# Scores on 64 rows, an earlier first norm and another order in the hierarchical part of a two-layer kernel

**Trace summary.** The page is one execution under the profiler, slowest core; times in us unless marked ns, Lnnn a source line. Parts: engine busy times, 40 slices in busy tenths (PEclk is TensorE's granted clock), DMA queues, the critical chain, the costliest instruction groups (busy, mean ns, idle before and its releaser), DMA issues.

```text
span 1018.0 us, 22840 instructions
## 1 busy us (share of the span) xinstructions
PE 892.7 (88%) x9320; PEld 544.2 (53%) x9368; DVE 554.2 (54%) x1533; ACT 464.7 (46%) x842; POOL 171.2 (17%) x327
## 2 busy tenths in 40 slices
PE   4388689899999979899999989889999998989787
PEld 2145356556554656557454646646554555656554
DVE  4372326664684535673776344665668253665344
ACT  1145266544336457653325556654314646645221
POOL 3000253201000145300000133500000025410000
PEclk9799589999999999999999999999999999999799
DMA  7400010000400020000400010000220011000000
GB/s 270 127 2 18 9 36 3 3 2 13 52 1 2 1 70 3 3 2 2 63 1 2 2 48 24 3 2 2 38 26 2 2 31 31 3 2 2 0 1 11
DMA packets 22744, 23.30 MB, mean 23 GB/s; under 512 B 5233, under 2 KB 21489, under 8 KB 22129
## 3 DMA queue, kind: packets, MB, share of 16 engines
q1 hardware_dynamic: 20192, 19.42, 8.6%
q10 hardware_dynamic: 2448, 2.43, 0.8%
HBM read 9.26 MB, written 1.05 MB: 10 GB/s over the span
## 4 chain that ended last, share of the span: by engine, by line
PE 54%; POOL 13%; issue 13%; DVE 12%; ACT 3%; DMA 2%; ACTq 1%; SPq 0%; POOLq 0%; DVEq 0%
PE psum L1619 10%; PE psum L1529 8%; PE psum L1495 6%; DVE maxima L1229 5%; PE psum L1514 5%; PE psum L1632 4%; PE psum L1568 3%; POOL s L826 3%; PE psum L1517 2%; POOL kT L806 2%; POOL rot L806 2%; POOL probs L806 2%; POOL qT L806 2%; DVE wide L1327 2%; PE psum L1498 2%
## 5 line engine op out<-in xcount | busy, mean ns | idle before, releaser
L1229 DVE TENSOR_REDUCE maxima<-psum 128x1 f32<-128x128 f32 (+3 forms) x512 | 230.1, 484 | 98.9 <-PE psum L1498 97.4
L896 ACT ACTIVATE probs<-psum 128x1024 f32<-128x1024 f32 (+3 forms) x256 | 174.0, 705 | 164.9 <-PE psum L1517 163.7
L1495 PE MATMUL psum<-ks,qs 128*128 128x128 bf16 (+3 forms) x512 | 146.9, 311 | 36.1 <-DVE maxima L1229 15.0
L1619 PE MATMUL psum<-hT,w_w 128*128 128x512 f32 x256 | 124.8, 611 | 3.8 <-DVE wide L1327 3.4
L1514 PE MATMUL psum<-qs,ks 128*128 128x256 bf16 (+3 forms) x512 | 109.9, 300 | 8.0 <-ACT probs L896 3.4
L1495 PEld LDWEIGHTS psum<-ks,qs 128*128 128x128 bf16 x512 | 49.5, 98 | 118.8 <-DVE maxima L1229 74.8
L1498 PE MATMUL psum<-hidden,ident_b 128*128 128x128 bf16 x512 | 109.3, 222 | 0.0
L1529 PE MATMUL psum<-probs,v_aug 128*12 128x512 f32 (+3 forms) x1024 | 93.1, 436 | 0.0
L1051 ACT ACTIVATE a_bd<-sT 32x256 f32<-32x256 f32 x192 | 78.7, 410 | 2.1
L743 POOL TENSOR_TENSOR var_eps<-mv,w_eps 128x4 f32<-128x4 f32 x8 | 1.6, 203 | 463.2 <-DVE mv L1171 463.2
L1762 PE MATMUL psum<-xn1T,w_qkv 128*128 128x512 f32 x128 | 73.7, 686 | 5.0 <-DVE x L1143 3.9
(11 more groups left out here) (153 smaller groups left out, 1233.7 us busy)
## 6 DMA issues: line engine op xcount, KB each, us to landing
w_w<-in_w SPq DMA_DIRECT2D x3, 1024.0 KB, 9.6
qs<-parts SPq DMA_DIRECT2D x48, 64.0 KB
ks<-parts SPq DMA_DIRECT2D x36, 64.0 KB
w_qkv<-in_qkv SPq DMA_DIRECT2D x1, 1536.0 KB, 6.9
qs<-parts SPq DMA_DIRECT2D x48, 32.0 KB
ks<-parts SPq DMA_DIRECT2D x48, 32.0 KB
x_sb<-in_x SPq DMA_DIRECT2D x4, 256.0 KB, 3.5
qs<-m_hi SPq DMA_DIRECT2D x64, 2.0 KB
```

Source lines behind the costliest of these rows:

```text
L896: act.activation(probs[:, n % P_RING, :, 0:width], psum[:, k:k + R, 0:width], ACT.Exp, scale=(1.0 / HD0, 1.0 / HD1 ** 0.5)[a])\
L1229: dve.tensor_reduce(maxima[:, g % 2, at:at + 1], s, AX.X, ALU.max)\
L1495: pe.matmul(psum[:, k, 0:(t + 1) * P], qs[:, C * r + c, t * P:(t + 1) * P], ks[:, c, 0:(t + 1) * P], start=True, stop=True)
L1619: ins = pe.matmul(psum[:, k + i, :], w[("w1", "w3")[i]][:, e, fc * P:(fc + 1) * P], hT[:, :], start=True, stop=True)
```

**Old kernel.**

| | before |
|---|---|
| time, median of 3 runs (range) | 1017.32 us (1016.02 to 1018.58) |
| profiled execution, its own time | 1020.44 us |
| its span | 1018.0 us |
| TensorE busy | 892.7 us (88%) |
| VectorE busy | 554.2 us (54%) |
| ScalarE busy | 464.7 us (46%) |
| GpSimd busy | 171.2 us (17%) |
| chain that ended last | TensorE 54%, GpSimd 13%, issue 13%, VectorE 12% |
| L1495 score product for a maximum, x512 | mean 311 ns |
| L1229 maximum, x512 | mean 484 ns |
| L1514 score product of a step, x512 | mean 300 ns |
| L1517 its mask, x512 | mean 219 ns |
| L896 exponential of a step, x256 | mean 705 ns |

**Reference program.**

```python
# block 0: causal attention, 16 heads of 8, beside a gated feed-forward part
scores = jnp.einsum('bhqd,bhkd->bhqk', q, k) * SCALE + add_mask
attn = jax.nn.softmax(scores, axis=-1)
...
h = jax.nn.silu(gate) * up
...
# block 1: hierarchical attention, 16 heads of 64: q, k, v pooled by pairs over 4 levels
q = q.reshape(q.shape[0], -1, 2, DIM_HEAD).mean(2)
k = k.reshape(k.shape[0], -1, 2, DIM_HEAD).mean(2)
v = v.reshape(v.shape[0], -1, 2, DIM_HEAD).sum(2)
...
S = S - S.max(-1, keepdims=True)
A = jnp.exp(S)
y = jnp.einsum('bnij,bnjd->bnid', A, v1b)
...
out = Ysum / (Asum + EPS)[..., None]
...
# block 1 beside it: causal attention, 16 heads of 4, then 8 experts of which 2 count
scores = jnp.einsum('bhqd,bhkd->bhqk', q, k) / jnp.sqrt(jnp.float32(HD))
attn = jax.nn.softmax(scores, axis=-1)
...
y = jnp.einsum('ted,te->td', y_e, gate)
```

**Modification.**

- The scores beside the steps, and those of the steps, run over the 64 rows of their own head parity, and neighbouring ones use different halves. Each mask becomes two products on 64 rows. The 32 maxima ahead of the steps keep 128 rows.
- The maxima of each attention take another order (parities alternate); beside the first attention's first 12 steps there are one and two in turn, in place of two.
- After the maxima of the first attention its scores turn over three pairs of banks in place of two.
- The first batch's norm waits for three small arrays only; the other early weights are cast behind it, and the late ones are loaded by ScalarE's queue once the stacks are filled.
- In the hierarchical part the pooled queries of a group are made before its first unit, the keys after its first; the add of the output's bias comes behind the second unit. One value projection, the first two steps of the second attention and the sums of the denominators are worked earlier.
- ScalarE, not VectorE, spreads the reciprocal sums.

```diff
-MT_AT = 6
-TURN = (0, 3, 1, 2)
+
+
+def mt_at(a, g):
+    return 4 if a == 0 and g == G - 1 else 6
+
+
+TURN = ((0, 3, 1, 2), (3, 0, 2, 1))
+
+
+def place_of(i):
+
+    r, k = i % R, i // R
+    return r, k // T, TURN[r][k % T]
 LAG = 3
 MAXIMA = G * SOFT
 PAIRS = G * STEPS
 
 
-AHEAD, BESIDE_FROM = (2 * SOFT, 2 * SOFT), (0, 0)
+AHEAD = (2 * SOFT, 2 * SOFT)
+BESIDE_SHARE = ((1, 2) * 6 + (2,) * 7, (2,) * 16)
...
+def st_place(a, n):
+
+    from_here = last_turn(0) + 1
+    if a == 0 and n >= from_here:
+        return (2, 0, 1)[(n - from_here) % 3] if from_here % 2 == 0 else (2, 1, 0)[(n - from_here) % 3]
+    return ST_PLACES[n % len(ST_PLACES)]
...
-ENDINGS = {2: ("asum",), 14: ("widen",)}
+ENDINGS = {}
+WIDEN = (6, 10, 18, 22)
+IN_FRONT = 2
...
-    return (values[:2], values[2:] + ahead[:2], ahead[2:])[r]
+    return (values[:2] if g else values[1:2], values[2:] + ahead[:2], ahead[2:])[r]
+
+
+FRONT = [("hv", 0, 0)]
...
-            sp.wait_ge(in_first[0], 16 * len(FIRST))
-            for name in REST:
-                sp.dma_start(w[name][:], dram[name]).then_inc(in_rest[0], 16)
...
+                def base():
+                    pool.wait_ge(*nth(xn1_done, b, T))
+                    pool.wait_ge(*nth(out_done, b, 0))
+                    pool.tensor_tensor(x1[:, :, :], x_sb[:, :, :],
+                                       w["b_out"][:, :].unsqueeze(1).to_broadcast([P, T, D]), ALU.add)\
+                        .then_inc(base_done[0], 1)
...
+                pair_sums(0, 0)
                 for u in range(UNITS):
                     pool.wait_ge(*nth(hmax_done, b, u + 1))
                     pool.tensor_tensor(s32[:, u % 2, :, :], s32[:, u % 2, :, :],
                                        hmx[:, u % 2, :].unsqueeze(2).to_broadcast([P, 2 * GH, 32]),
                                        ALU.subtract).then_inc(hsub_done[0], 1)
-                    if u % 3 < 2:
-                        pair_sums(u // 3, u % 3)
+                    if u % 3 == 0:
+                        pair_sums(u // 3, 1)
+                    elif u % 3 == 2 and u + 1 < UNITS:
+                        pair_sums(u // 3 + 1, 0)
+                    if u == 1:
+                        base()
...
+            for name in NORM:
+                act.dma_start(w[name][:], dram[name]).then_inc(in_norm[0], 16)
...
+                    if a == 1 and step in WIDEN:
+                        widen(b, WIDEN.index(step))
...
+            def widen(b, t):
+
+                if t >= 2:
+                    act.wait_ge(*fill(b, "spread", t - 2, 1))
+                else:
+                    act.wait_ge(*nth(arc_done, b, 1))
+                act.activation(rc_wide[:, t % 2, :, :], a_rc[:, 1, t, :].unsqueeze(2).to_broadcast([P, H, HDH]),
+                               ACT.Copy).then_inc(wide_rc[0], 1)
...
+                if not moe:
+                    act.wait_ge(*nth(stack_in[0], b, 16 * STACK_DMAS[0]))
+                    for name in REST:
+                        act.dma_start(w[name][:], dram[name]).then_inc(in_rest[0], 16)
...
+                    if u == UNITS + 1:
+                        attention(b, 1, range(IN_FRONT))
...
-            dve.wait_ge(in_first[0], 16 * len(FIRST))
-            dve.tensor_copy(ident_b[:, :], w["ident"][:, :]).then_inc(setup_dve[0], 1)
-            for name in ("gate", "up", "down"):
-                dve.tensor_copy(w_f[name][:, :], w_int[name]).then_inc(setup_dve[0], 1)
-            dve.wait_ge(setup_pool[0], SETUP_POOL)
...
+            def weights():
+
+                dve.wait_ge(in_first[0], 16 * len(FIRST))
+                dve.tensor_copy(ident_b[:, :], w["ident"][:, :]).then_inc(setup_dve[0], 1)
+                dve.wait_ge(setup_pool[0], 5)
+                for r, half in itertools.product(range(R), range(2)):
+                    rows = slice(SLOT * r, SLOT * r + SLOT)
+                    dve.tensor_copy(ident_h[rows, half, SLOT * half:SLOT * half + SLOT], w["ident"][rows, rows])\
+                        .then_inc(setup_dve[0], 1)
+                for name in ("gate", "up", "down"):
+                    dve.tensor_copy(w_f[name][:, :], w_int[name]).then_inc(setup_dve[0], 1)
+
             def junction(b, after):
                 if not b:
                     stats0(after)
                     norm0(after)
+                    weights()
...
+                ending(b, "asum")
...
-            def scores_q(b, a, g, i):
-
-                r, cc, t = i // (SOFT // R), i // T % (GH // R), TURN[i % T]
+            def scores_q(b, a, g, i, beside):
+
+                r, cc, t = place_of(i)
                 c = g * GH // R + cc
                 k = product(b, "smax", a, g, i)
-                pe.matmul(psum[:, k, 0:(t + 1) * P], qs[:, C * r + c, t * P:(t + 1) * P],
-                          ks[:, c, 0:(t + 1) * P], start=True, stop=True)
-
-                pe.matmul(psum[:, k, t * P:(t + 1) * P], ident_b[:, :], hidden[:, 0, :], start=False, stop=True,
-                          skip_group_check=True).then_inc(*ends(b, "smax", a, g, i))
+                rows = slice(SLOT * r, SLOT * r + SLOT) if beside else slice(0, P)
+                pe.matmul(psum[:, k, 0:(t + 1) * P], qs[rows, C * r + c, t * P:(t + 1) * P],
+                          ks[rows, c, 0:(t + 1) * P], start=True, stop=True)
+                if not beside:
+                    pe.matmul(psum[:, k, t * P:(t + 1) * P], ident_b[:, :], hidden[:, :], start=False, stop=True,
+                              skip_group_check=True).then_inc(*ends(b, "smax", a, g, i))
+                    return
+                for half in range(2):
+                    n = t * P + SLOT * half
+                    ins = pe.matmul(psum[:, k, n:(t + 1) * P], ident_h[rows, half, :],
+                                    hidden_h[rows, 0, half, SLOT * half:P], start=False, stop=(half == 1),
+                                    skip_group_check=True)
+                ins.then_inc(*ends(b, "smax", a, g, i))
...
                 for r in range(R):
-                    pe.matmul(psum[:, k + r, 0:N - kb * P], ks[:, c, kb * P:(kb + 1) * P],
-                              qs[:, C * r + c, kb * P:N], start=True, stop=True)
-                for r in range(R):
-                    ins = pe.matmul(psum[:, k + r, 0:P], ident_b[:, :], hidden[:, 1, :], start=False, stop=True,
-                                    skip_group_check=True)
+                    rows = slice(SLOT * r, SLOT * r + SLOT)
+                    pe.matmul(psum[:, k + r, 0:N - kb * P], ks[rows, c, kb * P:(kb + 1) * P],
+                              qs[rows, C * r + c, kb * P:N], start=True, stop=True)
+                for half in range(2):
+                    n = SLOT * (half + 1)
+                    for r in range(R):
+                        rows = slice(SLOT * r, SLOT * r + SLOT)
+                        ins = pe.matmul(psum[:, k + r, 0:n], ident_h[rows, half, :], hidden_h[rows, 1, half, 0:n],
+                                        start=False, stop=(half == 1), skip_group_check=True)
...
-            pe.wait_ge(in_first[0], 16 * len(FIRST))
-            pe.wait_ge(setup_pool[0], SETUP_POOL)
-            pe.wait_ge(setup_dve[0], SETUP_DVE)
+            pe.wait_ge(in_norm[0], 16 * len(NORM))
...
+                    if u == UNITS + 1:
+                        for n in range(IN_FRONT):
+                            scores_k(b, 1, 0, n)
+                        ending(b, "asum")
...
+NORM = ["eps", "neg_half", "ident"]
+FIRST = ["qk0", "v0", "gate", "up", "rope0", "o0", "down", "bo"]
+REST = [k for k in RESIDENT if k not in NORM + FIRST]
```

More of the change, by code:

```diff
@@ L30 @@
+import itertools
 from contextlib import ExitStack
@@ L165, in maximum_beside @@
 def maximum_beside(a, n):
-    k = R * (n - BESIDE_FROM[a]) + AHEAD[a]
-    return [k + i for i in range(R) if AHEAD[a] <= k + i < MAXIMA]
+    k = AHEAD[a] + sum(BESIDE_SHARE[a][:n])
+    return list(range(k, k + BESIDE_SHARE[a][n])) if n < len(BESIDE_SHARE[a]) else []
 def places_beside(a, n):
@@ L177, in last_turn @@
 def last_turn(a):
-    return BESIDE_FROM[a] + (MAXIMA - AHEAD[a]) // R + 1
+    return len(BESIDE_SHARE[a]) + 1
 def weighed_first(u):
@@ L269, in maxima @@
         use(BANK + smax_bank(a, n), "smax", a, g, i)
-        if g and i == MT_AT:
+        if g and i == mt_at(a, g):
             use(BANK + mt_bank(a, g - 1), "mT", a, g - 1)
@@ L278, in attention @@
                 maxima(a, k)
-            if g < G:
-                use(ST_PLACES[n % len(ST_PLACES)], "st", a, g, i)
+            if g < G and n >= (0, IN_FRONT)[a]:
+                use(st_place(a, n), "st", a, g, i)
             for k in between:
@@ L353, in rest @@
         for key in projections(0):
+            use(2, *key)
+        for key in FRONT:
             use(3, *key)
@@ L359, in rest @@
                 maxima(1, n)
+            if u == UNITS + 1:
+                for n in range(IN_FRONT):
+                    use(st_place(1, n), "st", 1, 0, n)
+                ending("asum")
```

(96 more changed lines are left out.)

**Outcome.** Run time stayed within half a per cent, down by 0.46%.

| | before | after |
|---|---|---|
| time, median (range) of 20 runs | 1018.10 us (1016.02 to 1020.29) | 1011.92 us (1007.49 to 1023.45) |
| ratio to before | | 0.9954, 95% interval 0.9933 to 0.9974 |
| profiled execution, its own time | 1020.44 us | 1011.33 us |
| its span, mean granted clock | 1018.0 us, 0.963 | 1009.5 us, 0.937 |
| TensorE busy | 892.7 us | 871.7 us |

By the ratio the kernel is 0.5% faster, where 6% was forecast. The ratio goes by the fast runs (three of the changed kernel's 20, from 1022.6 us up, are slow) and lies nearer to the ratio of the means than to that of the medians, 0.9939. TensorE's clock has two levels in the records, 1.2 and 2.4 GHz; a mean of 0.963 over 1018.0 us is (1 - 0.963) x 2 x 1018.0 = 75 us at the lower one, a mean of 0.937 over 1009.5 us is 127 us.

What follows compares the result with a forecast made beforehand. The prediction took mostly TensorE to bound both attentions, GpSimd's pair sums the hierarchical part and weight loads the start. Its terms, 30, 28 and 7 us, made 65: 1017 - 65 = 952, stated as 955 us, range 930 to 986.

Steps and rivals of the forecast that it cites:

- 30 us for 64 rows in 256 steps: Attention steps: 64-row products overlap in array halves, TensorE loses up to 51 us; 30 us counted, third bank pair included.
- 28 us in the hierarchical part: Hierarchical part: earlier query sums end TensorE's work sooner and the bias add leaves the start; 7 us a batch.
- 7 us in the first batch: Start: norm about 4 us earlier, stack transfer freed of weight loads, loads now meeting the maxima's rows; 7 us together.
- Most of the 8.41 us goes: First batch's start: most of the 8.41 us the stack's transfer took among the weight loads was to vanish.
- The rival for slower: Attention steps: halves don't overlap, four more matmuls a step cost 61 us against 35 gained; 1043 us, chance of slower 0.04.

**Why the prediction was wrong.**

The forecast was 955 us, 62 us less than the 1017 measured before, in a range of 930 to 986; 1012 us came out, 6 us less. The direction was right and the size wrong by ten times; what gain there is comes from the hierarchical part.

The main cause: the change makes its gain in the hierarchical part and gives most of it back in the first attention. GpSimd's new order is worth 26 us (1019.8 us without it, 993.7 with it, the first attention's maxima at two beside a step in both). Spreading these maxima, one and two beside a step in place of two, costs 18 us (1011.9 us with it, 993.7 without it). The forecast didn't price that line at all. The step that failed by most is a term that it did price: 30 us for the scores on 64 rows and the third pair of banks, where the 64 rows measured 3.3.

The forecast added 30, 28 (hierarchical part) and 7 (start) to 65 us. If the parts add, the runs give 26 for GpSimd's order, 3 for the 64 rows and -18 for the pace; with 6 measured in all, about -5 us is left for the start and for the other pieces (the third pair of banks, the value projection, two steps and the sums worked earlier, ScalarE's spreading), most of which no run took alone. So of the 59 us between 65 and 6, 27 lie in the 64-row term, 18 in the pace, 12 in the start and those pieces and 2 in the hierarchical part. With the pace and GpSimd's order both as before and all else of the change in, the kernel took 1019.8 us, and the kernel before, run beside it, 1019.4.

- *Not priced: fewer maxima per step.* It looked like relief for VectorE. But the turned maxima of a group are negated, sent by four small transfers and needed by the next group's first step. In the chain 5.4 us passed from the maxima around the turn to the waiting products, and a step takes about 1.3 us, so the turn has to be four to five steps ahead. At two a step the maxima of the second to fourth group are turned in time; at one and a half they aren't. TensorE waited 19.4 us for `qs<-m_lo` (the landing of the second part of the negated maxima) in 13 places, 4.4 us in one place with two a step again. The first attentions of the four batches took 153 us and 135 us. What of this is the clock's wasn't measured apart: 30 us of those 153 were at 1.2 GHz, and 12 of the 135.
- *Missed: 30 us for 64 rows in 256 steps.* The forecast counted 0.20 us of TensorE in each step, 51 us, of which 30 would be left. The overlap came as counted: two products of 384 columns take 0.34 us and not 0.49, the half masks 0.25 us. What was mis-sized is how much of it reaches the time. With two maxima beside a step in both, 64 rows against 128 are worth 3.3 us in all (993.7 and 997.0). A busy share of TensorE near 100% was read as its being the bound, yet a record holds its latency. In the second batch's first 16 steps the 64-row form took 1.78 us off TensorE's busy time and 1.0 us off the stage; the rest wasn't on the path. Of which waits held it there the runs say only that in that batch's first attention TensorE's weight loads still waited 6.9 us for VectorE's maxima. Past its first 16 steps the second attention gained 0.2 us. The Trainium skill, "TensorEngine Tiling (Array Packing)", section "PSUM Bottleneck", says that tiling speeds up TensorE but not the evacuation of PSUM. These numbers agree: in those 16 steps VectorE was busy 15.99 us with 64 rows and 16.10 with 128, ScalarE 11.18 and 11.31.
- *Missed: what the 64-row form does to the clock.* At the start of the third batch's second attention the granted clock was 0.72 over 13 us with 64 rows and 1.00 with 128, and in the second batch 16 narrow products there took 3.60 us in place of 1.91. Over the four batches the second attention's first 16 steps had 48 us at 1.2 GHz with 64 rows and 3 with 128, and took 115 and 105 us: 10 us lost, more than the 5 us that the first attentions gained in the same two profiled executions. Moving the narrow sums out of there brought no gain (1016.6 us), and 6.7 us at the lower clock stayed. The pair of runs shows that the fall hangs on the 64-row form; by what step wasn't measured. The Trainium skill, "TensorE: Matmul & The Clock Gate", Part 1, says that activity releases the throttle and that an idle TensorE goes to 1.2 GHz. A fall in the third batch's first attention agrees, with TensorE busy 3.19 of the 4.60 us before it and waiting for a row transfer among them. The fall at the start of the second attention isn't told by idle time: TensorE was busy 4.14 of the 5.70 us before it with 64 rows, and 4.05 of 5.70 with 128, where no fall came.
- *Right: 28 us in the hierarchical part.* 26 were measured, by the mechanism named: the third unit's scores no longer wait for the key sums, and the bias is off the start. The part went from 60.0 to 52.6 us in the third batch.
- *Missed: 7 us in the first batch.* An earlier norm and a stack's transfer free of loads were to bring them. The first transposes of the norm came only 1.7 us earlier (11.94 us, before 13.62). "Most of the 8.41 us goes" was wrong: with no load beside it the stack's transfer took 12.18 us, with the loads early again 10.60. The loads, moved behind it, then met the first row transfer (4.98 us in place of 1.68). The first exponential came at 65.5 us, 6.2 us later than before. With the loads early again it came at 60.5 us and the kernel took 1005.4 us, 6.5 less; with two maxima a step too, the loads were worth 2.7 us. Why the stack's transfer is longer than before wasn't tried.
- *The rival for slower* (halves that don't overlap) didn't come true: they overlap. The loss came from a line that neither side of the forecast had looked at.

**What to carry to other kernels.**

Before work is spread thinner beside a loop, find what its last piece releases: here a chain of turn, negation, four issues and a landing, over 4 us long, which has to start that much before its user; every gain in the steps shortens the lead further. A busy share near 100% doesn't show that an engine is the bound; look at its own waits too. Before the change TensorE's weight loads waited 6.4 us for VectorE's maxima and 3.8 us for ScalarE's exponentials in one first attention, and here the 64-row form gave about a tenth of the saving counted. And a cheaper form of the products can cost the clock: read the granted clock by stage with both forms before the saving is counted.
